# Transposes behind the next scores, two banks for scores, the mask on VectorE, and `down` two chunks later

### Which function is being tuned?

```python
x = x + tanh(g_xattn[0]) * moe_relu(norm(x), ctx)        # 8 experts, 2 for each token, routed by ctx
x = x + tanh(g_ffn[0])   * moe_swiglu(norm(x))           # 4 experts of 512, 2 for each token, dense here
x = x + tanh(g_xattn[1]) * attention(norm(x), ctx, mask) # 16 heads of 8 numbers
x = x + tanh(g_ffn[1])   * mlp_fp4(norm(x))              # 128 -> 352 -> 128, blockwise 4-bit rounding

# inside attention
scores = einsum("bhqd,bhkd->bhqk", q, k) / sqrt(8)
scores = where(mask[:, None] == 0, -1e9, scores)
p = softmax(scores, axis=-1)
attn = einsum("bhqk,bhkd->bhqd", p, v)
# inside an expert of moe_swiglu
h = silu(x @ w1[e]) * (x @ w3[e])
y = h @ w2[e]
```

### Which lines change?

Six edits:

- Banks: `s` has M0 and M1 to itself, in turn; all other steps take M2 and M3 in turn.
- The table puts `pt` of step i behind `s` of step i+1 in TensorE's queue (122.48 becomes 124.25; a step is 6).
- The mask product on TensorE is gone. VectorE's `max` becomes four `tensor_tensor_reduce` of 128 columns: each adds `mneg` to its part of the bank, writes it back, and takes the minimum into `nmax`.
- So that a minimum does for the maximum, the queries carry a negative scale, the mask is a large positive number, and exp has the scale -1.
- `down` stands one step (6 units) later, so two chunks behind `up`, save for the last two chunks of a group; `combine` and `acc` move with it, save for the last expert.
- Waits follow: `max` waits for the mask instead of `s`, and a mask buffer is written again once `max` has read it.

```diff
-MASKED = -2.0 ** 100
+MASKED = 2.0 ** 100
...
-         "q": 111.78, "s": 118.2, "pt": 122.48, "pv": 126.08, "wo": 147.6, "f_xt": 181.33,
+         "q": 111.78, "s": 118.2, "pt": 124.25, "pv": 126.08, "wo": 147.6, "f_xt": 181.33,
...
+LAG1 = 6.0
...
+def later(what, i):
+
+    if what == "down" and i % N1 < N1 - 2 or what in ("combine", "acc") and i % E1 < E1 - 1:
+        return LAG1
+    return LAG1 / 2 if what == "down" and i % N1 == N1 - 2 else 0
...
-    timed = [(PLACED.get((what, i), t), what, i) for t, what, i in timed]
+    timed = [(PLACED.get((what, i), t + later(what, i)), what, i) for t, what, i in timed]
...
-        mneg = [sb(f"mneg{i}", [P, S], fp32r) for i in range(2)]
+        mneg = [sb(f"mneg{i}", [P, S]) for i in range(2)]
...
+        s_at, other_at = numbered(pe_order, {"s"}), numbered(pe_order, M_STEPS - {"s"})
+
         def m_bank(step):
 
-            k = m_at[step]
-            return M[k % NM], m_emptied[k % NM], k // NM
+            n, k = (s_at[step], s_at[step] % 2) if step[0] == "s" else (other_at[step], 2 + other_at[step] % 2)
+            return M[k], m_emptied[k], n // 2
...
-            for w, dst, scale in ((0, WqT, DK ** -0.5), (1, WkT, 1.0)):
+            for w, dst, scale in ((0, WqT, -DK ** -0.5), (1, WkT, 1.0)):
...
-                        done = nc.scalar.activation(pr[i % 2][:, c], bank[:, c], ACT.Exp, bias=nmax[i % 4][:, r:r + 1], accum_out=rsum[b % 2][:, HB * r + j:HB * r + j + 1])
+                        done = nc.scalar.activation(pr[i % 2][:, c], bank[:, c], ACT.Exp, bias=nmax[i % 4][:, r:r + 1], scale=-1.0, accum_out=rsum[b % 2][:, HB * r + j:HB * r + j + 1])
...
-                        dve.wait_ge(m_full, m_at["s", (i - 1) * HB - 1] + 1)
+                        dve.wait_ge(nmax_done, (i - 1) * HB)
...
-                    nc.vector.tensor_reduce(nmax[i % 4][:, :], m_bank(("s", i))[0][:, :].rearrange("p (h k) -> p h k", h=HB), AX.X, ALU.max, negate=True).then_inc(nmax_done, 1)
+                    if i % HB == 0:
+                        dve.wait_ge(mask_made, i // HB + 1)
+                    bank = m_bank(("s", i))[0]
+                    for r in range(HB):
+                        c = slice(r * S, (r + 1) * S)
+                        ins = nc.vector.tensor_tensor_reduce(bank[:, c], bank[:, c], mneg[i // HB % 2][:, :], 1.0, BIG, ALU.add, ALU.min, nmax[i % 4][:, r:r + 1])
+                    ins.then_inc(nmax_done, 1)
...
-                        pe.wait_ge(mask_made, b + 1)
...
-                    nc.tensor.matmul(bank[:, :], ident_r[:, :], mneg[b % 2][:, :].unsqueeze(1).broadcast_to([P, HB, S]), start=True, stop=False)
...
-                        ins = nc.tensor.matmul(bank[:, h * S:(h + 1) * S], qst[g % 2][rows, h, t], kst[g % 2][rows, h, t], start=False, stop=(h == HB - 1))
+                        ins = nc.tensor.matmul(bank[:, h * S:(h + 1) * S], qst[g % 2][rows, h, t], kst[g % 2][rows, h, t], start=True, stop=True)
```

More of the change, by code:

```diff
@@ L631, in _ @@
             nc.scalar.activation(qk_turn[:, 0, :].rearrange("a (j d i) -> a i j d", j=HB, d=DK), qk_rows[:, 0, :].rearrange("a (i j d) -> a i j d", i=HB, j=HB),
-                                 ACT.Copy, scale=DK ** -0.5)
+                                 ACT.Copy, scale=-DK ** -0.5)
             nc.scalar.activation(qk_turn[:, 1, :].rearrange("a (j d i) -> a i j d", j=HB, d=DK), qk_rows[:, 1, :].rearrange("a (i j d) -> a i j d", i=HB, j=HB),
```

### What does the profiler show before the change?

One profiled execution on the slowest core, in us unless ns is written; L12 is line 12 of the kernel. 1 busy time (PEld: TensorE's weight loads), 2 busy tenths in 40 slices (PEclk: granted clock), 3 DMA queues, 4 the chain that ended last, 5 costly groups with the idle time before them and its releaser, 6 DMA issues.

```text
span 1232.0 us, 17588 instructions
## 1 busy us (share of the span) xinstructions
PE 981.5 (80%) x5276; PEld 698.8 (57%) x5276; DVE 753.5 (61%) x1764; ACT 626.4 (51%) x1875; POOL 581.1 (47%) x637
## 2 busy tenths in 40 slices
PE   6340799992886997988889798888878888988883
PEld 6220688881654665665566566556655655655551
DVE  3525467563584785776588577657857767654232
ACT  2631466561343765555555565655655656654440
POOL 2477433334555356537345563734555453541213
PEclk9965799996998999979898998998999999997676
DMA  9799577652501001021002102100210200210000
GB/s 276 241 369 343 181 278 264 241 198 59 61 1 28 7 5 37 5 37 26 15 9 31 37 6 37 28 13 10 31 37 5 37 10 6 33 12 12 7 5 5
DMA packets 126513, 93.66 MB, mean 76 GB/s; under 512 B 77546, under 2 KB 105684, under 8 KB 121684
## 3 DMA queue, kind: packets, MB, share of 16 engines
q1 hardware_dynamic: 121268, 82.05, 24.4%
q0 software_dynamic: 4096, 8.40, 2.5%
q10 hardware_dynamic: 1056, 2.10, 0.6%
HBM read 59.46 MB, written 33.06 MB: 75 GB/s over the span
## 4 chain that ended last, share of the span: by engine, by line
PE 44%; POOL 22%; DVE 12%; issue 10%; ACT 9%; DMA 2%; SPq 0%; POOLq 0%; DVEq 0%; ACTq 0%
ACT pr L769 6%; PE U L1124 5%; POOL xs_dram L516 5%; POOL yg L568 4%; PE M L1329 4%; PE U L1128 4%; PE U L1125 4%; POOL h_lo L577 4%; PE M L1335 4%; PE M L1362 3%; DVE xin L967 3%; PE Y L1128 2%; PE M L1326 2%; PE M L1374 2%; PE Y L1124 2%
## 5 line engine op out<-in xcount | busy, mean ns | idle before, releaser
L577 POOL TENSOR_TENSOR h_lo<-h,h_hi 128x512 fp32r<-128x512 f32 x128 | 164.9, 1288 | 237.4 <-ACT h_hi L740 237.1
L769 ACT ACTIVATE pr<-M,nmax 128x128 f32<-128x128 f32 x512 | 180.7, 370 | 51.6 <-DVE nmax L1063 51.4
L734 ACT ACTIVATE h<-U 128x512 f32<-128x512 f32 x128 | 76.4, 597 | 135.5 <-PE U L1128 135.2
L1063 DVE TENSOR_REDUCE nmax<-M 128x4 f32<-128x512 f32 x128 | 87.4, 682 | 86.9 <-PE M L1329 86.3
L1124 PE MATMUL U<-xn_hi,w_hi 128*128 128x512 f32 x256 | 125.3, 489 | 8.1 <-DVE h L1012 6.4
L1008 DVE SCALAR_TENSOR_TENSOR h<-h,U 128x512 f32<-128x512 f32 x128 | 87.5, 683 | 64.2 <-ACT h L734 64.0
L1335 PE MATMUL M<-ident,pr 128*128 128x128 f32 x512 | 84.2, 290 | 42.3 <-ACT pr L769 42.2
L1125 PE MATMUL U<-xn_hi,w_lo 128*128 128x512 f32 x256 | 107.5, 420 | 0.0
L1128 PE MATMUL U<-xn_lo,w_hi 128*128 128x512 f32 x256 | 107.4, 420 | 0.0
L769 ACT ACTIVATION_READ_ACCUMULATOR pr<-M,nmax 128x1 f32 x512 | 107.3, 210 | 0.0
L740 ACT ACTIVATE h_hi<-h 128x512 fp32r<-128x512 f32 x128 | 81.5, 637 | 48.8 <-DVE h L1012 46.7
(11 more groups left out here) (309 smaller groups left out, 2346.7 us busy)
## 6 DMA issues: line engine op xcount, KB each, us to landing
wt<-w_dram SPq DMA_DIRECT2D x23, 1024.0 KB, 4.7
w_dram<-wt SPq DMA_DIRECT2D x8, 1024.0 KB, 8.3
xs_dram<-xr SPq DMA_DIRECT2D x1, 5888.0 KB, 19.7
ys_dram<-acc SPq DMA_DIRECT2D x12, 256.0 KB, 2.3
key_stack<-k_dram SPq DMA_DIRECT2D x48, 64.0 KB
wt<-k_dram SPq DMA_DIRECT2D x48, 64.0 KB
ys_dram<-part SPq DMA_DIRECT2D x11, 256.0 KB, 2.1
pr<-in_L_xattn_W SPq DMA_DIRECT2D x8, 256.0 KB, 6.2
```

Of the source, the lines that this page charges most:

```text
L577: nc.gpsimd.tensor_tensor(h_lo[i % 4][:, :], h32[i % 3][:, :], h_hi[i % 4][:, :].bitcast(fp32), ALU.subtract).then_inc(lo_done, 1)
L769: done = nc.scalar.activation(pr[i % 2][:, c], bank[:, c], ACT.Exp, bias=nmax[i % 4][:, r:r + 1], accum_out=rsum[b % 2][:, HB * r + j:HB * ...
L1063: nc.vector.tensor_reduce(nmax[i % 4][:, :], m_bank(("s", i))[0][:, :].rearrange("p (h k) -> p h k", h=HB), AX.X, ALU.max, negate=True).th ...
```

### How fast was the old version?

| | |
|---|---|
| time, median of 3 runs | 1242.68 us (1236.83 to 1244.21) |
| the profiled execution | 1233.73 us |
| its span, first to last instruction | 1232.0 us |
| PE busy | 981.5 us (80%), 5276 products |
| DVE busy | 753.5 us (61%), 1764 instructions |
| ACT busy | 626.4 us (51%), 1875 instructions |
| POOL busy | 581.1 us (47%), 637 instructions |
| mean granted TensorE clock | 0.897 |

### What happened to the run time?

New time over old: 0.9735, so faster.

| | before | after |
|---|---|---|
| time, median of 4 runs | 1242.65 us (1236.83 to 1244.21) | 1208.98 us (1203.68 to 1212.88) |
| ratio, 95% interval | | 0.9735 [0.968, 0.9789] |
| span of the profiled execution | 1232.0 us | 1204.3 us |
| PE busy | 981.5 us | 958.4 us |
| DVE busy | 753.5 us | 793.0 us |

A forecast was written before the change was run, and what follows sets the result against it. VectorE was taken to bound the middle's short steps, the closed chain the last stage. First stage -6, middle 0 to +1 and last stage -20 gave about -26 from 1242.7: 1217 us, expected 1200 to 1235, full range 1185 to 1254.

The forecast's parts named there:

- The last stage, -20 us: After 1085 us, attention and quantised network alone: scores issued ahead of transposes save 20 us, ends -8 and -32.
- there the chain is the pace: Last stage: the chain from exp through the next maximum sets the step, 5.3 us, on average 5.5.
- The middle, +0.15 us a group: Seven stretches of experts beside attention: costs and gains nearly cancel, 0 to +1 us over seven, ends -5 and +10.
- In the short steps VectorE is the full engine: Middle group: VectorE fills five short steps, such as 5.11 of 5.21 us, so they lengthen, +2.8 us a group.
- The steps cannot borrow from each other: Middle group: `up` waits for the previous chunk's gated and swiglu, so each step lasts as its fuller engine plus waits.
- third rival: Middle groups: the closed chain, not VectorE, sets the short steps; -35 us in all, 1182 us; chance 0.12.
- The mask product: 0.23 us: TensorE's score steps: removing it saves 0.23 us a step, counting only in six of a group's 16 steps.
- `down` two chunks later: -2.2 us a group, -6 in the first stage: Group boundaries and first stage: h_lo arrives in time, saving 2.2 us a group and 6 (ends -2 and -10).
- The banks, +0.7 us a group: Quantised network's steps: `f_u` waits for the copy of `pt` to empty its bank, 0.35 us twice a group.
- The first, no overlap of the eight instructions: VectorE's score step: mask and maximum run at full length, +8 us in sum, 1250 us; chance 0.20.
- The second: Two shared banks and the quantised network's chain take over the waits: +20 us, 1237 us, no change; chance 0.13.
- the rule weighed: VectorE's score step: by the skill's rules, eight instructions each stand for their full length, giving the upper bound.

The follow-up runs named there:

- no_mask: Changed kernel with the mask back as a product on TensorE and the maximum as one reduction: 1220.13 us, ratio to before 0.989.
- no_fill: Changed kernel without the three clock-keeping products in each step of the last stage: 1197.55 us, ratio to before 0.9683.
- M and O without L: Changed kernel without the added lag of `down`, mask on VectorE and new order with its banks kept: 1216.52 us, ratio to before 0.9861.
- L alone: Kernel before with only `down`, `combine` and `acc` one step later: 1231.81 us, ratio to before 0.9973.
- plus_product: Changed kernel with one more 512-column TensorE product ahead of each score step, its result overwritten: 1227.52 us, ratio to before 0.9932.
- O: Kernel before with only transposes behind the next scores and the scores in two banks of their own: 1235.59 us, ratio to before 0.9976.
- rotating: Changed kernel with its four banks in rotation over all TensorE steps again: 1250.27 us, ratio to before 1.0132.
- plus_reduction: Changed kernel with one more 512-column VectorE reduction, result unread, ahead of each score step's four minima: 1241.6 us, ratio to before 1.0035.
- M alone: Kernel before with only the mask and minimum moved to VectorE: 1230.4 us, ratio to before 0.9958.

### Why was the prediction right in sum and wrong in its parts?

**The time** (1217 forecast, 1209 measured) held, and so did the wait that `down` loses. What was to bound the middle and the last stage did not: these two terms missed by 26 and 22 us in opposite directions, so that the total is good is luck.

**The last stage, -20 us (ends -8 and -32): measured +1.8, outside its ends.** This is the term that was most wrong. The limits were right: the new loop at 3.0 to 3.5 us (steps of 3.08 to 3.55 us stand in no_mask at clock 1.00), and "TensorE's own sequence is next", 3 us at the high clock and near 5 at the low one (3.23 and 5.0 to 5.9). What failed is the sentence "there the chain is the pace", and with it the "1.0 us off each of 20 steps". Its 5.3 us come from the step at 1142.67, which ran at a clock of 0.50, and the mean of 5.5 mixes all clocks and the quantised network's steps; the new loop was then priced mostly at the high clock. At the same clock there was little to gain: 4.2 us at the high clock, where it is now 3.84 to 4.23, and 5.3 to 5.9 at 0.50, where TensorE's own sequence with its three fills is as long. Nine of the twenty steps now run at 0.67 or less; seven, in part the same ones, last 6.5 us or more, with the quantised network's work in them. I had named both limits and then charged neither. no_fill shows the first: taking three products out of that sequence gave 9.6 us, but even so the stage is only 7.8 us shorter than before. The rest is argued from the steps' lengths and was not tried by itself. The +1.8 itself says nothing: M and O without L has 144.3 us.

**The middle, +0.15 us a group: measured -26 us in all, outside -5 to +10.** Two sentences failed. One is "In the short steps VectorE is the full engine". In three of the five that it names, have TensorE busy longer: 4.36 against 3.80 us, 4.29 against 3.87, 6.80 against 6.48. These steps (4.58, 4.53 and 7.19 us) fell by 0.7 to 1.2 us and are now exactly as long as TensorE is busy. The other is "The steps cannot borrow from each other". Work of VectorE that stands behind swiglu does not hold up the next `up`: L977 starts in the step of 3.81 us and ends 5.19 us behind it. So the price of 0.6 for the maximum (0.36 measured) and 0.6 for the combine, less the step's idle time, was wrong in kind and not only in size; 0.96 less 0.7 would still have made these steps longer. In the first step the closed chain was as long as VectorE's queue (L alone, above). This is the third rival's mechanism (0.12; it had -35 us here), beside TensorE's queue, which plus_product prices. It cannot be had from the order alone: O's middle did not get shorter.

**The mask product: 0.23 us, counted in six of 16 steps.** The size held (0.22 to 0.25 in plus_product's short steps), the count did not: 19 to 24 us over 128 steps is 0.15 to 0.19 a step, two thirds to four fifths of its full price and not under four tenths.

**`down` two chunks later: -2.2 us a group, -6 in the first stage.** The wait is gone as forecast (32.9 to 0.3, where I said under 8). The three steps at the boundary fell by 0.2, 2.5 and 1.8 us, more than the 2.8 of waits in the earlier trace rows, in part by the clock (0.81 to 1.00 in the last of them); the first group fell by 2.0 and the stretch behind it by 2.8. Alone the edit gives 3 us, with the order 11 to 16: the forecast gave it its price regardless of the other two edits. The cost at `f_xt` is there but small: in the middle stage TensorE waits 19.3 us for `late` where it waited 13.5, 0.8 us a group; 0.65 was the term.

**The banks, +0.7 us a group.** I priced only what two banks take away and never what the rotation would cost in the new order. rotating shows that price: 41 to 49 us. The term itself was not measured; it was the wrong comparison.

**Small slips in the working.** The second step has 0.23 us of idle time in the earlier trace rows, not 0.13, and the lower bound of the maximum takes 0.07 us for a read whose row has 0.09; neither moves the sum by more than 1 us.

**The rivals.** The first, no overlap of the eight instructions, is out: 0.25 us a pair. Its sensitivity was right, though: plus_reduction puts 0.60 us more on each score step and lands at 1241.6 us: no gain is left, as it said of a maximum of some 1.65 us (0.96 and 0.60 are 1.56). The second hardly appears: the bank that hqT holds costs some 0.5 us in each of five groups, and the wait at `f_xt` 0.8 us a group. As for the rule weighed: each of the four does stand in the trace as two instructions, as the Trainium skill, "VectorE: DVE Perf Modes", section "Two Vector instructions with no wait between them", says. The conclusion drawn from "The DRAIN you can't avoid" of the same page, that each then takes its full length, fails; it left out what that section adds, that a next op which is not held starts earlier. The trace agrees with the addition: the next main instruction starts 0.25 us on, before the 0.33 of the last is over, and with the read of 0.14.

**Still open:** why the granted clock differs between equal groups of one kernel (0.87 to 0.95 in plus_product), and why it fell in the middle, from 0.94 to 0.91, which the forecast had named as a danger. The long step of 10.76 us goes in large part with the mask edit (9.71 with M alone, 8.45 with L alone); it is 9.43 in plus_product, at a clock of 0.97 where it was 0.77.

### What carries over to other kernels?

Two edits that each shorten one engine's part of a closed chain can be worth nothing until the chain is opened, and an edit that opens it can be worth nothing until the engines behind it have room: measure them in pairs, and don't price them one by one from the trace. When work is issued earlier, ask who holds its buffers meanwhile: here the assignment of four banks decided over 40 us. And products that only keep the clock up belong, if anywhere, where the engine waits anyway; in the sequence that set the pace of this last stage they cost more than they brought. Before a stage is called bound by one chain, compare its steps at the same clock, and when a wait is put down to one engine, look whether another had only just finished.

### What did the runs show of the hardware that was not expected?

- A two-input VectorE reduction of 128 columns that also writes its result to PSUM starts every 0.25 us, with a duration of 0.30 to 0.33; its accumulator read (0.14 us) starts together with the next one and adds nothing to the distance. Beside it stands 0.20 us for a plain product of the same size into SBUF; the same instruction with its output in SBUF was not run, so a price of writing PSUM is not shown by itself.
- The last stage was faster at a mean granted clock of 0.67 (139.3 us) and 0.64 (139.4) than at 0.73 (148.9).
- Equal groups of one kernel took 102.2 to 109.2 us, in step with a granted clock of 0.95 to 0.87.
